# Attention values of one kind stored, the other made on GpSimd; the order of one chunk and three waits changed

## Chip, cores and metric

One core of a Trainium2 chip runs the whole program. The metric is the time of one execution in microseconds (us) of device time; lower is better. Engines are named as in the profile: PE (TensorE), DVE (VectorE), ACT (ScalarE), POOL (GpSimd), SP (SyncE, which here only starts DMAs).

## The reference

Batch 2, sequence 2048, width 256, 16 heads of 16, all in f32. Attention has relative positions: keys and values each get a row of a table of 41, chosen by the clipped distance between query and key.

```
q, k, v = x @ W.T + b                         (for each head)
idx  = clip(pos_k - pos_q, -20, 20) + 20
attn = softmax((q.k + q.rel_k[idx]) / 4)
att  = (attn @ v + sum_k attn * rel_v[idx]) @ Wo.T + bo
x1 = layernorm(x + att)
rw = softmax(mean(x1) @ Wr + br); top 2 experts of 8, weights softmaxed again
y  = layernorm(x1 + sum over 2 experts of w * (gelu(x1 @ W1 + b1) @ W2 + b2)) * gamma + beta
out = layernorm(x1 + y)
```

## The kernel before, in words

Four programs run one after the other, with a barrier between them: `setup` (small tables), `project`, `attention`, `experts`. The change touches the second and third.

**Two kinds of values and keys.** For a key far to the left of its query the table row is `rel_v[0]`, far to the right it is `rel_v[40]`. So the far part of the relative values is folded into the values: kind 0 is v + rel_v[0], kind 1 is v + rel_v[40]. They differ by a constant row of 16 numbers per head. Keys have two kinds in the same way. Only the band near the diagonal is handled apart (the copies `pw` by GpSimd at L1055 and the matmuls of jobs "w", L819).

**project** (L182 to L411) goes through 8 chunks of 512 tokens. PE transposes the chunk (L306) and makes queries and keys (L315) and values (L322) in PSUM. ACT adds biases (L340, L345) and makes the first bf16 part (L351), DVE the rest and the second part (L388, L391), GpSimd the third (L361). DVE adds the value bias for both kinds (L407, `vbias` prepared at L378): 8 operations a chunk. SP stores each chunk: 4 DMAs of queries, 8 of keys (L243), 8 of values (L247: 4 head groups by 2 kinds), and starts the load of the chunk after next between them (L230). Its queue is served in the order in which it is written.

**attention** (L462 to L1186) handles 8 groups (2 batches by 4 head groups). A group has 4 chunks of 512 queries, a chunk has 16 steps, one for each tile of 128 keys, in the order of the hand-written table `ORDER[qc]`. A step is: scores, transposed, of the tile against 512 queries for two pairs of heads (`second`, L849 to L876), exp by ACT (L981), and one step later the product with the values (`values`, L878 to L896, which reads kind 1 for columns before the tile and kind 0 behind it). A tile that lies on the diagonal of the chunk (an own tile: 4 of 16) also takes in the near rows (L863) and corner parts (L873). Its exponentials, and those of the neighbours, are copied into `pw` by GpSimd (`band`, L1049). ACT may run PRB = 4 steps ahead of these copies and of `values`.

Between the three parts of each step PE works on a stream of jobs (`run_job`), 3 to 6 per step by the plans at L614 to L619. "m" is a piece of plain scores for the row maxima of a later chunk (L845, reduced by DVE at L1107 or L1112). "d" is the relative rows of queries (L784, copied by ACT at L959 and written to DRAM). "r" turns the maxima (L808), "w" and "t" finish the outputs of the group before (L819, L829; DVE at L1122 to L1142). All jobs share three PSUM banks, freed by `s_taken`. In chunk 3 of a group (`PLAN_A`) the jobs are the first maxima of the next group, so that group's keys must be loaded over the present ones while chunk 3 runs. SP does it in `load_first` (L698): `NEAR` and `END` are the numbers of steps of chunk 3 after which tiles 0 to 3 of kind 0 (`s_knear`) and tiles 12 to 15 of kind 1 (`s_kend`) are free. `hold` is a wait of SP, ahead of all that stands behind it in its queue.

GpSimd's program for a chunk: take the maxima off the near rows (`take_off`, L1044), the band copies step by step, and, behind step 11, split the corners for the following chunk (`split_corners`, L1018, four operations).

The lines below are those of the profile.

Of the kernel before, what the change touches and what calls it, by code (L numbers as in the profile page):

```python
# [12 lines left out]
P = 128  # L13
# [168 lines left out]
def project(nc, t, x, wq, bq, wk, bk, wv, bv, wo, rel_k, rel_v):  # L182


    with ExitStack() as ctx:  # L185
# [10 lines left out]
        vbias = sb("vbias", [P, 2, H, HD], F32)  # L196
# [5 lines left out]
        vst = sb("vst", [P, 2, NG, 2, TPC, HG, VW], F32)  # L202
# [14 lines left out]
        STORES = 3 * 4 + 2 * NG  # L217
# [7 lines left out]
        def _(sp):  # L225
# [7 lines left out]
            def store(n):  # L233
# [10 lines left out]
                sp.wait_ge(s_vst, 2 * TPC * (n + 1))  # L244
                for hg in range(NG):
                    for kind in range(2):
                        sp.dma_start(t["vp"][b * NG + hg, kind, :, TPC * c:TPC * (c + 1), :].rearrange("p t x -> p (t x)"),  # L247
                                     vst[:, n % 2, hg, kind, :, :, :].rearrange("p t h d -> p (t h d)")
                                     ).then_inc(s_st[n % 2], 16)
# [40 lines left out]
        def _(pe):  # L290
# [9 lines left out]
            for n, b, c in CHUNKS:  # L300
# [17 lines left out]
                if n:  # L318
                    pe.wait_ge(s_vst, 2 * TPC * n)
# [34 lines left out]
        def _(pool):  # L354
            pool.memset(zero[:, :], 0.0).then_inc(s_zero, 1)
            pool.memset(vst[:, :, :, :, :, :, HD:VW].rearrange("p a g v t h o -> p (a g v t h) o"), 1.0).then_inc(s_vinit, 1)
# [8 lines left out]
        def _(dve):  # L365
# [10 lines left out]
            for v in range(2):  # L376
                for h in range(H):
                    ins = dve.tensor_tensor(vbias[:, v, h, :], vrow[:, HD * h:HD * h + HD], rrow[:, v, :], ALU.add)  # L378
# [14 lines left out]
            for n, b, c in CHUNKS:  # L393
# [10 lines left out]
                for tt in range(TPC):  # L404
                    dve.wait_ge(s_v, 2 * n + tt // 2 + 1)
                    for v in range(2):
                        dve.tensor_tensor(vst[:, n % 2, :, v, tt, :, 0:HD],  # L407
                                          ps[:, 6 + tt // 2, E * (tt % 2):E * (tt % 2) + E].rearrange(
                                              "p (g h d) -> p g h d", g=NG, h=HG),
                                          vbias[:, v, :, :].rearrange("p (g h) d -> p g h d", g=NG), ALU.add).then_inc(s_vst, 1)  # L410
# [51 lines left out]
def attention(nc, t):  # L462
# [7 lines left out]
    with ExitStack() as ctx:  # L470
# [25 lines left out]
        (s_v, s_qmid, s_qlast, s_kend, s_knear, s_krest, s_vnear, s_vrest, s_ones, s_job, s_taken, s_mc, s_mready,  # L496
         s_row, s_st, s_exp, s_pv, s_pw, s_oc, s_rcp, s_out, s_pwz, s_seen, s_copied, s_less, s_held,
         s_turned, s_summed) = [sem(n) for n in (
             "v_loaded", "q_mid_loaded", "q_last_loaded", "k_end_loaded", "k_near_loaded", "k_rest_loaded",
             "v_near_loaded", "v_rest_loaded", "ones_ready", "job_done", "job_taken", "max_chain", "max_split",  # L500
# [3 lines left out]
             "rel_turned", "rel_added")]  # L504
# [135 lines left out]
        def _(sp):  # L640
# [6 lines left out]
            def load_v(go, kind, a, e, s):  # L647
                src = (t["vp"][go[1], kind] if isinstance(go[0], int) else
                       t["vp"][bass.ds(go[0] + go[1], 1), kind].rearrange("o p t x -> (o p) t x"))
                first = a // P  # L650
                sp.dma_start(vs[:, kind, v_place(kind, first, first):v_place(kind, e // P, first)], src[:, a // P:e // P, :].rearrange("p t x -> p (t x)")
                             ).then_inc(s, 16)
# [45 lines left out]
            def load_first(go, last):  # L698
# [11 lines left out]
                load_v(go, 1, 0, P * NT, s_v)  # L710
# [8 lines left out]
                load_v(go, 1, P * NT, S, s_vnear)  # L719
                load_v(go, 0, 0, CH, s_vnear)  # L720

            def load_rest(go, last):
                if last:
                    hold(s_st, val(last, NST, NST))
                load_q(go, LQ, QC, s_qlast)
                load_k(go, 0, CH, S, s_krest)
                if last:
                    hold(s_pv, val(last, STEPS, STEPS + PV0))
                load_v(go, 0, CH, S, s_vrest)
# [1047 lines left out]
```

## Time and profile before

| | |
|---|---|
| median of 3 runs | 2705.2 us (2704.5 to 2707.57) |
| the profiled execution | 2706.88 us, of which the profile's span is 2704.8 us |
| projection | about 17 to 180 us |
| attention | about 180 to 2128 us |
| experts | from about 2128 us |
| busy in the span | PE 2396.9, DVE 1835.0, ACT 1317.3, POOL 691.4 us |
| moved by DMA | 219.64 MB |

The span runs from the first instruction to the last; 2.1 us lie around it. The profile's engines can be busy at the same time. "Idle before, releaser" says which instruction or DMA ended an engine's wait. The granted clock (PEclk) is 1.00 at 2.4 GHz and 0.50 at 1.2 GHz.

### The profile page before, as it was taken

To read this page: it belongs to the slowest core of one execution; us is meant where nothing else is said; L and a number is where in the kernel's file an instruction comes from. 1 tells how busy PE (TensorE), PEld (TensorE's weight loads), DVE (VectorE), ACT (ScalarE), POOL (GpSimd) and SP (SyncE) were. 2 spreads that over 40 slices of the span, in tenths; PEclk is the share of its full clock that TensorE was granted. 3 is DMA by queue.
4 is the path that set the end of the run, shared out by engine and by line. 5 is a ranking of instruction groups with operands and counts; after the bars stand their busy time and mean duration, and the time that the engine had idled before them with its cause. 6 is when DMAs were issued, how large, how long until landed. Compare 5 with 4: busy or idle time off the path is not lost. (4 is left out here: it accounts for less than half of the span.)

```text
span 2704.8 us, 44976 instructions
## 1 busy us (share of the span) xinstructions
PE 2396.9 (89%) x16280; PEld 1132.9 (42%) x16280; DVE 1835.0 (68%) x4873; ACT 1317.3 (49%) x1541; POOL 691.4 (26%) x1022
## 2 busy tenths in 40 slices
PE   5838999899999899999989998998999669989998
PEld 3412433433443343343334334343434436656666
DVE  4848887887788788878878887887885343322213
ACT  2512665466466546646654664665467223332232
POOL 1552332322233222323331322333133120000000
PEclk9956999999999999999999999999999879999999
DMA  5875234343423343442334344233421330001000
GB/s 178 276 216 113 66 67 101 68 101 87 89 64 69 83 86 88 96 90 64 71 82 86 76 107 87 69 71 83 86 69 30 77 109 23 9 17 62 8 8 16
DMA packets 459095, 219.64 MB, mean 81 GB/s; under 512 B 246902, under 2 KB 448122, under 8 KB 458874
## 3 DMA queue, kind: packets, MB, share of 16 engines
q1 hardware_dynamic: 367514, 175.71, 27.9%
q10 hardware_dynamic: 91360, 41.05, 5.7%
q8 instruction: 130, 2.13, 0.3%
q14 instruction: 91, 0.75, 0.1%
HBM read 133.22 MB, written 83.02 MB: 80 GB/s over the span
## 5 line engine op out<-in xcount | busy, mean ns | idle before, releaser
L1107 DVE TENSOR_REDUCE mx<-sc_ps 128x1 f32<-128x512 f32 (+5 forms) x2368 | 1257.9, 570 | 292.7 <-PE sc_ps L845 275.2
L981 ACT ACTIVATE pr<-st_ps 128x1024 f32<-128x1024 f32 x1024 | 1000.0, 1022 | 715.3 <-PE st_ps L865 466.9
L845 PE MATMUL sc_ps<-ks,qs 96*128 96x512 bf16 (+3 forms) x2432 | 724.8, 361 | 101.2 <-DMA ks<-k_parts 30.1
L865 PE MATMUL st_ps<-qs,ks 99*128 99x512 bf16 (+3 forms) x2304 | 612.2, 348 | 9.0 <-DMA qs<-mt 4.6
L892 PE MATMUL o_ps<-pr,vs 128*32 128x512 f32 (+4 forms) x5120 | 567.3, 532 | 0.5 <-ACT pr L981 0.5
L1055 POOL COPY pw<-pr 32x128 f32<-32x128 f32 (+3 forms) x752 | 230.0, 306 | 1107.9 <-ACT pr L981 1008.5
L845 PEld LDWEIGHTS sc_ps<-ks,qs 96*128 96x128 bf16 x2432 | 196.7, 97 | 639.3 <-DVE mx L1107 269.0
L865 PEld LDWEIGHTS st_ps<-qs,ks 99*128 99x128 bf16 x2304 | 216.2, 100 | 200.3 <-ACT pr L981 77.8
L1496 PE MATMUL hp_ps<-x1t,w1s 128*128 128x512 f32 x512 | 232.1, 606 | 20.2 <-ACT hid L1572 17.0
L1572 ACT ACTIVATE hid<-hp_ps,b1s 128x512 f32<-128x512 f32 x128 | 86.1, 686 | 273.6 <-PE hp_ps L1496 273.4
L1693 DVE SCALAR_TENSOR_TENSOR y<-op_ps,wb,y 128x256 f32<-128x256 f32 x60 | 24.9, 478 | 280.2 <-PE op_ps L1510 280.2
L1510 PE MATMUL op_ps<-w2s,hid 128*128 128x256 f32 x960 | 212.5, 383 | 0.0
L1112 DVE CUSTOM_DVE_ANT_0 near<-sc_ps,near 128x160 f32<-128x160 f32 (+1 forms) x704 | 204.3, 290 | 0.0
L1510 PEld LDWEIGHTS op_ps<-w2s,hid 128*128 128x128 f32 x960 | 184.4, 192 | 32.4 <-issue 7.6
L892 PEld LDWEIGHTS o_ps<-pr,vs 128*32 128x32 f32 x5120 | 113.1, 110 | 175.2 <-issue 122.3
L959 ACT ACTIVATE band_rows<-sc_ps 128x332 f32<-128x332 f32 (+1 forms) x215 | 110.0, 512 | 144.9 <-PE sc_ps L784 135.2
L1044 POOL TENSOR_TENSOR near<-near,mneg 128x2048 f32<-128x2048 f32 x32 | 115.4, 3607 | 207.0 <-PE sc_ps L819 178.0
L1496 PEld LDWEIGHTS hp_ps<-x1t,w1s 128*128 128x128 f32 x512 | 97.1, 194 | 141.5 <-issue 108.4
L863 PE MATMUL st_ps<-ident,near 128*128 128x128 f32 x512 | 142.8, 279 | 2.3 <-ACT pr L981 0.7
L784 PE MATMUL sc_ps<-line,qs 96*128 96x166 bf16 x528 | 77.9, 248 | 40.0 <-PEq L185 29.6
L1414 POOL TENSOR_TENSOR xbeta<-x,rows 128x256 f32<-128x256 f32 x32 | 27.2, 883 | 318.7 <-DVE z L1609 318.7
L873 PEld LDWEIGHTS st_ps<-pick,cparts 96*128 96x128 bf16 x960 | 73.1, 97 | 36.5 <-issue 2.4
(153 smaller groups left out, 1675.1 us busy)
## 6 DMA issues: line engine op xcount, KB each, us to landing
near<-skewed_rows SPq DMA_DIRECT2D x32, 1280.0 KB, 7.2
skewed_rows<-band_rows ACTq DMA_DIRECT2D x98, 220.5 KB, 2.9
skewed_rows<-band_rows ACTq DMA_DIRECT2D x117, 147.0 KB, 2.0
k_parts<-parts SPq DMA_DIRECT2D x64, 192.0 KB, 3.4
qs<-q_parts SPq DMA_DIRECT2D x192, 64.0 KB, 2.6
ks<-k_parts SPq DMA_DIRECT2D x144, 64.0 KB, 2.4
ks<-k_parts SPq DMA_DIRECT2D x48, 192.0 KB, 6.4
v_ones<-vst SPq DMA_DIRECT2D x64, 136.0 KB, 2.3
```

Source lines behind the costliest of these rows:

```text
L845: mm = pe.matmul(bank[:, a - lo:e - lo], qs[0:KR, qc, h, q0:q0 + P], ks[0:KR, kind, h, a:e], start=(i == 0), stop=True, skip_group_check=True)
L863: mm = pe.transpose(st[:, h, place:place + P], near[:, qc % 2, row + kt, HP:HP + P], ident[:, :])
L865: mm = pe.matmul(st[:, h, a - CH * qc:e - CH * qc], ks[:, kind, h, P * kt:P * kt + P], qs[:, qc, h, a - CH * qc:e - CH * qc], start=(i == ...
L892: mm = pe.matmul(ops[HP * h:HP * h + HP, a - CH * qc:e - CH * qc], vs[:, kind, place:place + HP], pr[:, n % PRB, h, a - CH * qc:e - CH * q ...
L959: act.activation(band_rows[:, i, 0:n, :].rearrange("p n w -> p (n w)"), sc[:, at % RING, 0:RW * n], ACT.Copy).then_inc(s_copied, 1)
L981: act.activation(pr[:, n % PRB, 2 * pair:2 * pair + 2, :], st[:, 2 * pair:2 * pair + 2, :], ACT.Exp).then_inc(s_exp, 1)
L1044: pool.tensor_tensor(own, own, mneg[:, :].unsqueeze(2).to_broadcast([P, HG * TPC, P]), ALU.add).then_inc(s_less, 1)
L1055: pool.tensor_copy(pw[a:e, :, lo:lo + m], pr[a:e, n % PRB, :, lo - CH * qc:lo - CH * qc + m]).then_inc(s_pw, 1)
L1107: ins = dve.tensor_reduce(mx[:, row, place:place + 1], bank[:, a:e], AX.X, ALU.max)
L1112: ins = dve.tensor_tensor_reduce(part, bank[:, a:e], part, 1.0, LOWEST, ALU.add, ALU.max, mx[:, row, place:place + 1])
L1496: mm = pe.matmul(hp[:, f % 2, :], w1s[:, k, kk, P * f:P * f + P], x1t[:, b, kk, CH * c:CH * (c + 1)], start=(kk == 0), stop=(kk == KE - 1))
L1510: mm = pe.matmul(op[:, k, i // 2, E * (i % 2):E * (i % 2) + E], hid[:, m % 2, f, P * i:P * i + P], w2s[:, k, f, :], start=(f == 0), stop=( ...
```

## The change

Of the diff, hunks that only rename semaphores or change shapes and counts with them are left out. Values: `vbias`, `vst` and the DRAM buffer `vp` lose the kind; only kind 1 is computed, stored and loaded. A row `turnv` holds rel_v[0] - rel_v[40] (and 0 for the column of ones). In chunk 0 of each group GpSimd adds it to the loaded kind 1 and writes kind 0, tiles 0 to 3 at step 1, tiles 4 to 11 and 12 to 15 at step 10. PE waits for these (`s_vmade`) where it waited for the loads.

Waits and order: `ORDER[3]` has the own tiles 12 to 15 at steps 4 to 7, behind tiles 0 to 3, so `NEAR` becomes 4 (from 5) and `END` 8 (from 9). The corner split stands behind step 8 instead of 11. The last value load of a group and its hold are gone from `load_rest`. In job "t" DVE frees the PSUM bank after the addition instead of after the product, and the store of the outputs waits on a semaphore of its own (`s_ready`).

```diff
@@ -193,13 +193,13 @@
         rrow = sb("rrow", [P, 2, HD], F32)
-        vbias = sb("vbias", [P, 2, H, HD], F32)
+        vbias = sb("vbias", [P, H, HD], F32)
         xn = sb("xn", [P, 2, TPC, E], F32)
...
         parts = sb("parts", [P, 2, 3, PARTS, KE, CH], BF16)
-        vst = sb("vst", [P, 2, NG, 2, TPC, HG, VW], F32)
+        vst = sb("vst", [P, 2, NG, TPC, HG, VW], F32)
         ps = ctx.enter_context(nc.psum_tensor("proj_ps", [P, 8, CH], F32))
@@ -241,12 +241,10 @@
                             sp.dma_start(dst.rearrange("a p t -> p a t"), src).then_inc(s_st[n % 2], 16)
-                sp.wait_ge(s_vst, 2 * TPC * (n + 1))
+                sp.wait_ge(s_vst, TPC * (n + 1))
                 for hg in range(NG):
-                    for kind in range(2):
-                        sp.dma_start(t["vp"][b * NG + hg, kind, :, TPC * c:TPC * (c + 1), :].rearrange("p t x -> p (t x)"),
-                                     vst[:, n % 2, hg, kind, :, :, :].rearrange("p t h d -> p (t h d)")
-                                     ).then_inc(s_st[n % 2], 16)
+                    sp.dma_start(t["vp"][b * NG + hg, :, TPC * c:TPC * (c + 1), :].rearrange("p t x -> p (t x)"),
+                                 vst[:, n % 2, hg, :, :, :].rearrange("p t h d -> p (t h d)")).then_inc(s_st[n % 2], 16)
 
@@ -373,9 +371,10 @@
             chain.link(dve, dve.tensor_scalar(bias[:, 2, :], bcol[:, 1, :], rcol[:, 1:2], None, ALU.add))
-            for v in range(2):
-                for h in range(H):
-                    ins = dve.tensor_tensor(vbias[:, v, h, :], vrow[:, HD * h:HD * h + HD], rrow[:, v, :], ALU.add)
+            dve.memset(t["turnv"][:, HD:VW], 0.0)
+            dve.tensor_tensor(t["turnv"][:, 0:HD], rrow[:, 0, :], rrow[:, 1, :], ALU.subtract)
+            for h in range(H):
+                ins = dve.tensor_tensor(vbias[:, h, :], vrow[:, HD * h:HD * h + HD], rrow[:, 1, :], ALU.add)
             ins.then_inc(s_bias, 1)
@@ -403,11 +402,10 @@
                     dve.wait_ge(s_v, 2 * n + tt // 2 + 1)
-                    for v in range(2):
-                        dve.tensor_tensor(vst[:, n % 2, :, v, tt, :, 0:HD],
-                                          ps[:, 6 + tt // 2, E * (tt % 2):E * (tt % 2) + E].rearrange(
-                                              "p (g h d) -> p g h d", g=NG, h=HG),
-                                          vbias[:, v, :, :].rearrange("p (g h) d -> p g h d", g=NG), ALU.add).then_inc(s_vst, 1)
+                    dve.tensor_tensor(vst[:, n % 2, :, tt, :, 0:HD],
+                                      ps[:, 6 + tt // 2, E * (tt % 2):E * (tt % 2) + E].rearrange(
+                                          "p (g h d) -> p g h d", g=NG, h=HG),
+                                      vbias[:, :, :].rearrange("p (g h) d -> p g h d", g=NG), ALU.add).then_inc(s_vst, 1)
             split(B * NC - 1)
@@ -515,7 +513,7 @@
                  [0, 7, 1, 8, 2, 9, 3, 10, 4, 11, 5, 12, 6, 13, 14, 15],
-                 [0, 1, 12, 2, 3, 13, 14, 4, 15, 11, 5, 6, 7, 8, 9, 10]]
+                 [0, 1, 2, 3, 12, 13, 14, 15, 4, 11, 5, 6, 7, 8, 9, 10]]
         NEAR = ORDER[QC - 1].index(TPC - 1) + 1
@@ -644,12 +642,10 @@
 
-            def load_v(go, kind, a, e, s):
-                src = (t["vp"][go[1], kind] if isinstance(go[0], int) else
-                       t["vp"][bass.ds(go[0] + go[1], 1), kind].rearrange("o p t x -> (o p) t x"))
+            def load_v(go, a, e, s):
                 first = a // P
-                sp.dma_start(vs[:, kind, v_place(kind, first, first):v_place(kind, e // P, first)], src[:, a // P:e // P, :].rearrange("p t x -> p (t x)")
-                             ).then_inc(s, 16)
+                sp.dma_start(vs[:, 1, v_place(1, first, first):v_place(1, e // P, first)],
+                             t["vp"][sum(go), :, first:e // P, :].rearrange("p t x -> p (t x)")).then_inc(s, 16)
 
@@ -716,21 +712,17 @@
                     hold(s_pv, val(last, STEPS, QT * LQ + max(END, NEAR) + PV0))
-                load_v(go, 1, P * NT, S, s_vnear)
-                load_v(go, 0, 0, CH, s_vnear)
+                load_v(go, P * NT, S, s_vend)
 
...
                 load_k(go, 0, CH, S, s_krest)
-                if last:
-                    hold(s_pv, val(last, STEPS, STEPS + PV0))
-                load_v(go, 0, CH, S, s_vrest)
 
...
 
-                sp.wait_ge(s_taken, val(go, NJ, NJ + (AT_B + JB.index(JWT[-1]) + 1 if sum(go) < B * NG - 1 else AT_A + len(JWT))))
+                sp.wait_ge(s_ready, val(go, QC, QC))
                 dst = (t["att"][go[1]] if isinstance(go[0], int) else
@@ -883,9 +874,10 @@
                 if n == ORDER[0].index(0):
-                    pe.wait_ge(s_vnear, val(go, 32, 32))
+                    pe.wait_ge(s_vend, val(go, 16, 16))
+                    pe.wait_ge(s_vmade, val(go, 3, 1))
                 if n == QT:
-                    pe.wait_ge(s_vrest, val(go, 16, 16))
+                    pe.wait_ge(s_vmade, val(go, 3, 3))
                 for i, (a, e, kind) in enumerate(column_pieces(kt, qc)):
@@ -1057,12 +1049,43 @@
 
+            def make_values(go, first, end, made):
+
+                a, e = v_place(0, first, first), v_place(0, end, first)
+                c, f = v_place(1, first, first), v_place(1, end, first)
+                per_head = lambda ap: ap.rearrange("p (x d) -> p x d", d=VW)
+                shift = t["turnv"][:, :].unsqueeze(1).to_broadcast([P, (end - first) * HG, VW])
+                pool.tensor_tensor(per_head(vs[:, 0, a:e]), per_head(vs[:, 1, c:f]), shift, ALU.add).then_inc(s_vmade, 1)
+                pool.wait_ge(s_vmade, val(go, 3, made))
+                pool.sem_inc(s_seen, 1)
+
+            def make_near_values(go):
+                if sum(go):
+                    pool.wait_ge(s_pv, val(go, STEPS, PV0 - QT + max(END, NEAR)))
+                    pool.sem_inc(s_seen, 1)
+                pool.wait_ge(s_v, val(go, 16, 16))
+                pool.sem_inc(s_seen, 1)
+                make_values(go, 0, TPC, 1)
+
+            def make_other_values(go):
+                if sum(go):
+                    pool.wait_ge(s_pv, val(go, STEPS, PV0))
+                    pool.sem_inc(s_seen, 1)
+                make_values(go, TPC, NT, 2)
+                pool.wait_ge(s_vend, val(go, 16, 16))
+                pool.sem_inc(s_seen, 1)
+                make_values(go, NT, QT, 3)
+
             def chunk(go, qc, following):
...
                         band(go, QT * qc + i)
-                    if i == 11 and following:
+                    if qc == 0 and i == 1:
+                        make_near_values(go)
+                    if qc == 0 and i == 10:
+                        make_other_values(go)
+                    if i == 8 and following:
                         split_corners(*following)
@@ -1136,11 +1159,12 @@
                                       w2[:, :].rearrange("p (q h d) -> p q h d", q=TPC, h=HG)[:, :, :, 0:HD],
-                                      ALU.add).then_inc(s_summed, 1)
+                                      ALU.add).then_inc(s_taken, 1)
                     dve.wait_ge(s_rcp, val(go, QC, n + 1 - QC))
-                    dve.wait_ge(s_summed, val(go, QC, n + 1 - QC))
-                    ins = dve.tensor_tensor(out, out, rcp[:, TPC * n:TPC * n + TPC, :].unsqueeze(3).to_broadcast([P, TPC, HG, HD]),
-                                            ALU.mult)
+                    dve.wait_ge(s_taken, val(go, NJ, at + 1))
+                    dve.tensor_tensor(out, out, rcp[:, TPC * n:TPC * n + TPC, :].unsqueeze(3).to_broadcast([P, TPC, HG, HD]),
+                                      ALU.mult).then_inc(s_ready, 1)
+                    return
                 ins.then_inc(s_taken, 1)
```

How the rows of two engines stand. The first place is PE in chunk 3 of the first group, behind the values of step 0, whose matmuls wait for the output bank. Names: `sc_ps` are the job banks, `st_ps` the scores, `near` the near rows of an own tile, `o_ps` the values' product. Before:

```order
L892 MATMUL o_ps<-pr,vs 32x512 [waits o_copied,exp_done]
L892 MATMUL o_ps<-pr,vs 32x512 x3
L845 MATMUL sc_ps<-ks,qs 128x512 [waits job_taken]
L863 MATMUL st_ps<-ident,near 128x128 [waits max_taken_off,exp_done]
L865 MATMUL st_ps<-qs,ks 128x384
L863 MATMUL st_ps<-ident,near 128x128
L865 MATMUL st_ps<-qs,ks 128x384
L873 MATMUL st_ps<-pick,cparts 128x32 x2
L784 MATMUL sc_ps<-line,qs 128x166 [waits job_taken]
```

And in the change:

```order
L884 MATMUL o_ps<-pr,vs 32x512 [waits o_copied,exp_done]
L884 MATMUL o_ps<-pr,vs 32x512 x3
L836 MATMUL sc_ps<-ks,qs 128x512 [waits job_taken]
L856 MATMUL st_ps<-qs,ks 128x512 [waits exp_done]
L856 MATMUL st_ps<-qs,ks 128x512
L775 MATMUL sc_ps<-line,qs 128x166 [waits job_taken]
```

The own tile's scores have left step 2, and a plain tile stands there; the jobs stay at their steps. The second place is POOL in chunk 0 of a later group, between the copies of step 7 and those of step 11. Before, without a split there:

```order
L1055 COPY pw<-pr 64x4x32 [waits band_copied]
L1055 COPY pw<-pr 32x4x32 [waits band_copied]
L1055 COPY pw<-pr 32x4x32 [waits band_copied,exp_done]
L1055 COPY pw<-pr 96x4x32 [waits band_copied]
L1055 COPY pw<-pr 128x4x64 [waits band_copied]
```

And in the change:

```order
L1047 COPY pw<-pr 32x4x32 [waits band_copied]
L1016 CAST cparts<-side 96x2x16x32 [waits band_copied,side_loaded]
L1019 TENSOR_TENSOR side<-side,cparts 64x1024 [waits corner_split]
L1023 CAST cparts<-side 64x2x16x32 [waits corner_split]
L1027 TENSOR_TENSOR cparts<-side,cparts 32x2x16x32 [waits corner_split]
L1047 COPY pw<-pr 32x4x32 [waits corner_split,exp_done]
...
L1047 COPY pw<-pr 32x4x32 [waits band_copied]
L1058 TENSOR_TENSOR vs<-vs,turnv 128x544 [waits band_copied,pv_done]
L1058 TENSOR_TENSOR vs<-vs,turnv 128x272 [waits first_kind_made,v_end_loaded]
L1047 COPY pw<-pr 32x4x32 [waits first_kind_made,exp_done]
```

The split stands in front of the copies of step 9, and the two additions in front of those of step 11.

## Rows read from the trace of the kernel before

**Rows 1.** The page, busy time of each engine and its share of the span.
```profile
PE 2396.9 (89%) x16280; PEld 1132.9 (42%) x16280; DVE 1835.0 (68%) x4873; ACT 1317.3 (49%) x1541; POOL 691.4 (26%) x1022
```

**Rows 2.** Table by stretch: length, then each engine's busy us, PEclk, DMA share, GB/s.
```profile
17.00:180.00 163.00, 104.21 (x336) 61.58 (x336) 106.38 (x159) 60.10 (x81) 67.21 (x26) 0.85 0.82 252
105.60:120.20 14.60, 13.35 (x40) 7.45 (x40) 12.61 (x16) 7.34 (x10) 8.21 (x3) 0.88 0.91 283
150.00:180.00 30.00, 1.08 (x6) 0.60 (x4) 11.38 (x13) 1.77 (x2) 8.18 (x3) 0.56 0.90 260
940.00:1177.00 237.00, 219.07 (x1756) 91.42 (x1751) 193.27 (x520) 135.38 (x153) 68.43 (x114) 0.97 0.38 83
```

**Rows 3.** SP's queue in the projection (start us, us, engine, line, issues).
```profile
56.25 2.66 SPq L243 DMA_DIRECT2D q_parts<-parts  x4
...
109.08 4.45 SPq L247 DMA_DIRECT2D v_ones<-vst  x8
...
175.94 2.40 SPq L247 DMA_DIRECT2D v_ones<-vst  x5
```

**Rows 4.** Waits of PE and ACT in attention: us in total, times, longest.
```profile
PE sc_ps L845 <- DMA ks<-k_parts: 30.1, 14, 3.5
PE sc_ps L845 <- DVE on L1142: 19.1, 22, 1.1
ACT pr L981 <- POOL pw L1055: 19.6, 18, 1.3
```

**Rows 5.** Chunk 3 of the third group: PE and SP's queue in order of time.
```profile
901.04 2.70 SPq L178 DMA_DIRECT2D ks<-k_parts  x6
901.36 1.06 PE L892 MATMUL o_ps<-pr,vs 128*32 128x512 f32 x8
907.62 0.38 PE L845 MATMUL sc_ps<-ks,qs 96*128 96x512 bf16 x1 [2.56 <-DMA ks<-k_parts]
907.92 1.91 PE L892 MATMUL o_ps<-pr,vs 128*32 128x512 f32 x8
919.49 3.31 SPq L178 DMA_DIRECT2D ks<-k_parts  x6
924.71 0.38 PE L845 MATMUL sc_ps<-ks,qs 96*128 96x512 bf16 x1 [2.86 <-DMA ks<-k_parts]
```

**Rows 6.** Projection's DVE and PE: timeline, groups by line, one source (ns min/median/max).
```profile
32.58 2.82 DVE L378 TENSOR_TENSOR vbias<-vrow,rrow 128x16 f32<-128x16 f32 x32
L306 PE MATMUL proj_ps<-ident,xn 128*128 128x128 f32 x48 | 7.4, 303 | 8.6 <-DMA xn<-in_L_attn_hidden_states 8.6
L407 DVE TENSOR_TENSOR vst<-proj_ps,vbias 128x256 f32<-128x256 f32 x56 | 19.6, 416 | 7.0 <-PE proj_ps L322 5.2 <-DMA v_ones<-vst 1.8
L391 DVE CAST parts<-rest x24: 694/2500/2508, 52.4 to 159.2; 128x1024 bf16<-128x1024 f32 x24
```

**Rows 7.** Table by stretch: chunks 2 and 3 of the third group.
```profile
826.70:879.80 53.10, 49.59 (x372) 19.71 (x371) 44.78 (x123) 34.10 (x39) 17.22 (x29) 1.00 0.39 84
879.80:941.50 61.70, 54.09 (x373) 20.63 (x373) 44.69 (x125) 34.04 (x38) 16.97 (x28) 0.94 0.37 90
```

**Rows 8.** Table by stretch, the 4 us behind a key wait (two of 14 rows).
```profile
924.71:928.71 4.00, 4.00 (x26) 1.48 (x27) 1.45 (x3) 1.36 (x2) 1.32 (x2) 0.57 0.12 36
...
1862.30:1866.30 4.00, 4.00 (x43) 2.38 (x47) 2.71 (x12) 0.99 (x2) 1.55 (x5) 1.00 0.13 41
```

**Rows 9.** DVE beside the take-off, and L1142 as a source (ns min/median/max).
```profile
960.26 0.66 DVE L1107 TENSOR_REDUCE mx<-sc_ps 128x1 f32<-128x512 f32 x1
L1142 DVE TENSOR_TENSOR on<-on,rcp x32: 424/426/1200, 485.0 to 2127.4; 128x256 f32<-128x256 f32 x32
```

**Rows 10.** POOL in order of time, and a group by line.
```profile
959.60 3.61 POOL L1044 TENSOR_TENSOR near<-near,mneg 128x2048 f32<-128x2048 f32 x1 [25.08 <-PE sc_ps L819]
981.11 0.29 POOL L1055 COPY pw<-pr 96x128 f32<-96x128 f32 x1 [17.90 <-ACT pr L981]
L1027 POOL TENSOR_TENSOR side<-side,cparts 64x1024 f32<-64x1024 f32 x32 | 68.0, 2126 | 5.8 <-POOL cparts L1024 5.8
```

More of the change, by code:

```diff
@@ L216, in project @@
         CHUNKS = [(b * NC + c, b, c) for b in range(B) for c in range(NC)]
-        STORES = 3 * 4 + 2 * NG
+        STORES = 3 * 4 + NG
         B_LOADS = 16 * (5 + 2 * P // HD)
@@ L318, in _ @@
                 if n:
-                    pe.wait_ge(s_vst, 2 * TPC * n)
+                    pe.wait_ge(s_vst, TPC * n)
                 for tt in range(TPC):
@@ L355, in _ @@
             pool.memset(zero[:, :], 0.0).then_inc(s_zero, 1)
-            pool.memset(vst[:, :, :, :, :, :, HD:VW].rearrange("p a g v t h o -> p (a g v t h) o"), 1.0).then_inc(s_vinit, 1)
+            pool.memset(vst[:, :, :, :, :, HD:VW].rearrange("p a g t h o -> p (a g t h) o"), 1.0).then_inc(s_vinit, 1)
             for n, b, c in CHUNKS:
@@ L495, in attention @@
         ops = ctx.enter_context(nc.psum_tensor("o_ps", [P, CH], F32))
-        (s_v, s_qmid, s_qlast, s_kend, s_knear, s_krest, s_vnear, s_vrest, s_ones, s_job, s_taken, s_mc, s_mready,
+        (s_v, s_qmid, s_qlast, s_kend, s_knear, s_krest, s_vend, s_vmade, s_ones, s_job, s_taken, s_mc, s_mready,
          s_row, s_st, s_exp, s_pv, s_pw, s_oc, s_rcp, s_out, s_pwz, s_seen, s_copied, s_less, s_held,
-         s_turned, s_summed) = [sem(n) for n in (
+         s_turned, s_ready) = [sem(n) for n in (
              "v_loaded", "q_mid_loaded", "q_last_loaded", "k_end_loaded", "k_near_loaded", "k_rest_loaded",
-             "v_near_loaded", "v_rest_loaded", "ones_ready", "job_done", "job_taken", "max_chain", "max_split",
+             "v_end_loaded", "first_kind_made", "ones_ready", "job_done", "job_taken", "max_chain", "max_split",
              "max_rows", "st_done", "exp_done", "pv_done", "band_copied", "o_copied", "recip_done",
@@ L503, in attention @@
              "rows_copied", "max_taken_off", "load_held",
-             "rel_turned", "rel_added")]
+             "rel_turned", "outputs_ready")]
         s_near = [sem(f"near_loaded{i}") for i in range(2)]
@@ L709, in load_first @@
                     hold(s_pv, val(last, STEPS, QT * LQ + PV0))
-                load_v(go, 1, 0, P * NT, s_v)
+                load_v(go, 0, P * NT, s_v)
                 if last:
@@ L743, in _ @@
             load_q(first, 2, LQ, s_qmid)
-            load_v(first, 1, 0, P * NT, s_v)
-            load_v(first, 1, P * NT, S, s_vnear)
-            load_v(first, 0, 0, CH, s_vnear)
+            load_v(first, 0, P * NT, s_v)
+            load_v(first, P * NT, S, s_vend)
             load_rest(first, None)
@@ L1741, in program @@
             "side": dram("side_rows", [2, HG * TPC, P, SIDE], F32),
-            "vp": dram("v_ones", [B * NG, 2, P, QT, HG * VW], F32),
+            "vp": dram("v_ones", [B * NG, P, QT, HG * VW], F32),
+            "turnv": sb("turnv", [P, VW], F32),
             "att": dram("attended", [B * NG, S, GD], F32),
```

## The prediction

> **What bounds the kernel now.** I read first the split of the span by engine: TensorE (PE) is busy 2396.9 us, 89% of the span, VectorE 1835.0, ScalarE 1317.3, GpSimd 691.4 [rows 1]. That is an average over three programs, so the second view is a table by stretch [rows 2]. The projection (17 to 180 us) has PE at 104 of 163 us and the DMA engines at 0.82; a group of four heads in attention (940 to 1177 us) has PE at 219 of 237 us, VectorE at 193, GpSimd at 68; the experts behind it the change does not touch. The third view is SP's queue in the projection [rows 3]: it issues DMAs back to back from 56.25 us until the last store's issue ends at 175.94 + 2.40 = 178.3 us, chunk after chunk, and PE has long stopped: from 150 to 180 us it is busy 1.1 us [rows 2]. So the projection ends when SP's queue is empty. The fourth view is the list of PE's waits in the attention stretch [rows 4]: 30.1 us for keys in 14 waits, and 19.1 us for the last VectorE step of the outputs. The fifth places the key waits [rows 5]: both lie in chunk 3 of a group, whose job plan works on the next group's first maxima.
>
> **Projection.** 32 of the 64 value stores go. SP spends 4.45 us on eight of them [rows 3], 0.556 us each, so 32 x 0.556 = 17.8 us leave a queue that has no gap. Half of the 32 small bias sums go, 1.4 of the 2.82 us in front of the first copies [rows 6]; a memset and a subtraction of the same size (0.17 us) come in: about 1.1 us earlier. Of the eight 0.416 us sums per chunk [rows 6] four go; in chunk 0 some 0.5 us of that is ahead of the first store. If SP stays the bound the stage shrinks by 17.8 + 1.1 + 0.5 = 19.4 us.
> What is late next is PE with its tail. PE waited 8.6 us for inputs whose load sat behind the stores [rows 6]; it is busy 13.35 of a chunk's 14.6 us, part of that at 1.2 GHz [rows 2], so it could run a chunk in 13 us or less. PE now ends near 151 us; less 8.6 and 1.1 us it ends at 141.3. Behind it are four value sums (1.7), three splits of 1.2 + 2.5 us on VectorE (11.1; the 2.5 is the median cast [rows 6]), GpSimd's last part (2.1), four key stores (3.0) and four value stores (2.2): 161.4, against 178.3, 16.9 us less. I take **17 us**. The bounds: 19.4 above; below, 10, if VectorE (12.6 of 14.6 us busy in a chunk [rows 2], less 1.7) delays PE by 1 us in seven chunks.
> The rows speak for the queue, with the DMA engines close behind: 0.91 busy at 283 GB/s in one chunk [rows 2]. The Trainium skill (DMA: Bandwidth & Descriptors, "Issuing engines are not separate DMA queues") says that the time a sequencer takes to start a DMA is usually small beside the transfer. By that rule the bytes would count: 32 x 136 KB at 283 GB/s is 15.7 us, and the sum would be about 1 us smaller; the trace has both nearly full and cannot part them.
>
> **Key waits in attention.** `ORDER[3]` puts tiles 0 to 3 at steps 0 to 3 and tiles 12 to 15 at steps 4 to 7, so NEAR falls from 5 to 4 and END from 9 to 8: both key loads are released one step earlier, and a step is 53.1 / 16 = 3.3 us [rows 7]. The near load was issued at 901.04 and PE resumed at 907.62, having asked at 905.06 [rows 5]. Issued at 897.7 it lands near 904.3: 0.7 us to spare. SP's queue has nothing between its value load and this one but the hold. The end load was issued at 919.49, PE resumed at 924.71 and had asked at 921.85; 3.3 us earlier leaves 0.4 us. I take 28 of the 30.1 us.
> A second part comes with them. In the 4 us behind 12 of the 14 key waits the granted clock is 0.50 to 0.62 and PE gets through 23 to 26 matmuls; behind the other two, the shortest waits (1.3 and 1.4 us), it is 1.00 with 43 matmuls [rows 8]. The same eight value matmuls take 1.91 us at 1.2 GHz and 1.06 us at 2.4 GHz [rows 5]. A granted clock of 0.57 over 4 us is 3.4 us at half speed, which costs 1.7 us, 12 times; 20 us. Together 48, but part will be lost to the next limits, the three score banks and VectorE. A check is chunk 3 against chunk 2 of the same group: 373 and 372 matmuls, 44.7 and 44.8 us of VectorE, yet 61.7 against 53.1 us [rows 7]; 60.5 us, 7.4 more, is chunk 3 in the groups beside it, and 7.4 x 7 = 52 us is the upper bound. The lower is the near waits alone, shortened by half, about 8 us. I take **42 us**, 6.0 in each of the seven groups that have such a chunk.
>
> **Outputs.** PE's bank is now free after the sum, not after the product: 0.42 us earlier, 1.19 us where GpSimd runs beside it [rows 9]. But VectorE runs almost without a gap there (a transpose, a reciprocal, a sum, a product and a maximum for each output job), so PE then waits for it elsewhere. The 19.1 us bound the gain, 0 is the floor; **3 us**.
>
> **Values on GpSimd.** Three additions per group, 272 + 544 + 272 elements a partition. The nearest rows, 3.61 us for 2048 elements and 2.1 us for 1024 [rows 10], give 1.9 to 2.3 us, 8 x 2.3 = 18 us if all were exposed. They are hidden: the first stands behind the take-off that ends at 963.2 us, and its reader is the values matmul of step 5, whose exponentials GpSimd begins to copy at 981.1 us [rows 10]; the other two are needed by chunk 1, six steps (20 us) on. Queued behind them are band copies, and behind these ScalarE, which may run four steps ahead. Corner splitting (6.4 us: two operations of 2.1 us [rows 10], two of half that) moves from step 11 to step 8, in front of a band copy that ScalarE needs four steps, 13 us, later; taken with 1.4 us for the additions it stays hidden. Its side rows are loaded at a chunk's start.
> Beside a GpSimd operation VectorE is slower: the cast of 1024 elements takes 2.50 instead of 0.69 us, the output product 1.19 instead of 0.42 us [rows 6, 9]. The maximum over scores in PSUM is not: 0.66 us beside the take-off [rows 9]. So the new additions cost at most 0.8 us per group; I put **2 us** against the change. The Trainium skill (GPSIMD Engine Reference, "8. Key points") says that GpSimd shares its SBUF interfaces with VectorE and that they contend when VectorE has two SBUF inputs or a two-port mode. That is the rule against this change; the trace agrees, with the two pairs of durations above.
> Two value loads and one hold fewer per group on SP, own tiles that now stand together (the same matmuls in another order) and the store of the outputs on its own semaphore: nothing. SP mostly waits for others in attention.
>
> **Sum.** 17 + 42 + 3 - 2 = 60 us off the profiled execution's 2706.9 is 2646.9. The median of the runs shown is 1.7 us lower, so **2645 us**.
>
> **Rivals.**
> *The key waits stay* (chance 0.13): an earlier load meets traffic that is still in flight. For it: the near rows and queries of the coming chunk are loaded just ahead of it in the same queue. Against it: the mean DMA share of a group is 0.38 [rows 2], and halving the wait already takes away most low-clock stretches. Then 17 + 3 - 2 = 18 us: 2687.
> *The projection gives nothing back* (0.08), because VectorE or GpSimd takes the queue's place, or the 1.2 GHz stretch that begins in PE's idle time (0.56 from 150 to 180 us [rows 2]) lasts longer by what was won: 43 us: 2662.
> *GpSimd's queue becomes the bound, slower than before* (0.09): the split at step 8 and the additions make a band copy late, ScalarE's exponential waits for its buffer, PE for its scores. For it: 18 waits of ScalarE on band copies, each about 1 us, already exist [rows 4]. Against: GpSimd is busy 17 of 53 us in a chunk [rows 7]. At one lost step of 3.3 us in each of 31 chunks it costs 102 us: 2747; it outweighs the rest from 1.9 us per chunk.
> *The change does little* (0.05), the one-step lead being eaten by own tiles that now stand together and the stores' time by the DMA engines: within 5 us of 2705.
> The forecast itself has 0.65.
>
> **How the numbers follow.** The forecast's own range is 2624 to 2668: its terms at 19, 52 and 10 us and nothing against give 2624, at 12, 25 and 0 they give 2668. With the first two rivals inside, the range is **2622 to 2688**, leaving out the two last. A difference under 0.2% (5.4 us) can't be told from none. Faster: 0.65 + 0.13 + 0.08 + 0.01 = 0.87; the same 0.04; slower 0.09.
>
> **What would show it.** Right: SP's last store in the projection near 162 us; attention's first matmul near 164; no wait of PE for keys over 1 us; chunk 3 near 55 us; granted clock 1.00 behind it; each new GpSimd addition under 1.1 us and no wait of PE for it. Wrong: PE waiting for keys as before; a stage before attention that still ends after 170 us; ScalarE waits on band copies beyond 20 us in all.

## The result, and the profile after

The changed kernel takes 2606.8 us (median of 5 runs, 2602.9 to 2610.9), the kernel before 2707.6 beside it (5 runs). The ratio is 0.9633, 95% interval 0.9614 to 0.9652: 99 us less. The forecast was 2645 in a range of 2622 to 2688: the direction was right, the gain was under-forecast by some 39 us, and the result lies below the range. The profiled execution took 2606.84 us with a span of 2604.9, against 2706.88 and 2704.8.

The page, busy time of each engine in the kernel after:

```profile
PE 2358.8 (91%) x16280; PEld 1121.2 (43%) x16280; DVE 1777.4 (68%) x4827; ACT 1316.4 (51%) x1541; POOL 713.9 (27%) x1046
```

TensorE is 38 us less busy with the same 16280 matmuls [rows 1], since fewer of them ran at 1.2 GHz; the rest of the 99 us was idle time. The table by stretch of the kernel after, with the columns of [rows 2]: the projection, the same 14.6 us inside it, and chunks 2 and 3 of the third group:

```profile
17.00:165.00 148.00, 99.45 (x346) 60.53 (x346) 94.42 (x113) 59.97 (x83) 69.50 (x27) 0.88 0.82 248
105.60:120.20 14.60, 13.77 (x51) 8.80 (x50) 13.54 (x13) 9.13 (x13) 10.06 (x4) 1.00 0.86 265
781.00:832.70 51.70, 49.62 (x373) 19.68 (x371) 43.16 (x123) 34.11 (x39) 17.20 (x30) 1.00 0.45 86
832.70:886.30 53.60, 50.42 (x373) 19.70 (x373) 44.28 (x124) 34.05 (x38) 14.57 (x28) 1.00 0.46 101
```

Chunk 3 now takes 53.6 us where it took 61.7 [rows 7], at a granted clock of 1.00. SP's queue at the end of the projection and at the start of attention (start, us):

```profile
151.58 6.50 SPq L243 DMA_DIRECT2D k_parts<-parts  x8
158.12 2.08 SPq L246 DMA_DIRECT2D v_ones<-vst  x4
162.58 5.54 SPq L178 DMA_DIRECT2D ks<-k_parts  x12
```

The last value store's issue ends at 160.2 us, 18.1 us earlier than in [rows 3]. The longest waits of PE for VectorE with what is left of its wait for keys, and the wait of ScalarE for band copies, over the whole span (us in total, times, longest):

```profile
PE sc_ps L836 <- DVE mx L1130: 26.8, 85, 0.7
...
PE sc_ps L836 <- DVE mx L1135: 12.6, 45, 1.1
PE sc_ps L836 <- DVE on L1160: 10.6, 21, 0.6
...
PE sc_ps L836 <- DMA ks<-k_parts: 2.1, 2, 1.2
```

```profile
ACT pr L973 <- POOL pw L1047: 25.1, 22, 1.7
```

Of PE's waits for keys, 30.1 us in 14 waits in [rows 4], 2.1 us in two waits are left. Nearly gone too is a second row, which [rows 4] does not show and which stood above it in the same view of the kernel before:

```profile
PE sc_ps L808 <- DVE mparts L1154: 32.2, 23, 2.4
```

`L808` is the matmul of the "r" job that closes a chunk: PE turns the maxima, which VectorE has split into three bf16 parts, so that they can go into the next chunk's queries. 32.2 us in 23 waits for VectorE's last small operation, as much as the keys. The prediction did not price it. In the kernel after, 2.4 us of it are left, one wait at the very start.

### The profile page after: what moved, and what is told of

The parts are those of the page before. It is cut to its first block and busy times, and to the rows that moved or that the text cites. A ratio compares the mean times of both kernels' runs of the same rounds, so it can differ in the third digit from the quotient of the medians.

```text
span 2604.9 us, 44953 instructions
## 1 busy us (share of the span) xinstructions
PE 2358.8 (91%) x16280; PEld 1121.2 (43%) x16280; DVE 1777.4 (68%) x4827; ACT 1316.4 (51%) x1541; POOL 713.9 (27%) x1046
## 3 DMA queue, kind: packets, MB, share of 16 engines
q8 instruction: 130, 2.13, 0.4%
## 5 line engine op out<-in xcount | busy, mean ns | idle before, releaser
L836 PE MATMUL sc_ps<-ks,qs 96*128 96x512 bf16 (+3 forms) x2432 | 713.3, 357 | 71.4 <-DVE mx L1130 26.8
L856 PE MATMUL st_ps<-qs,ks 99*128 99x512 bf16 (+3 forms) x2304 | 606.1, 345 | 10.4 <-ACT pr L973 4.8
L884 PE MATMUL o_ps<-pr,vs 128*32 128x512 f32 (+4 forms) x5120 | 553.2, 521 | 0.4 <-ACT pr L973 0.4
L1520 PE MATMUL hp_ps<-x1t,w1s 128*128 128x512 f32 x512 | 232.2, 606 | 20.8 <-ACT hid L1596 16.9
```

The costliest lines, as they stand in the source:

```text
L836: mm = pe.matmul(bank[:, a - lo:e - lo], qs[0:KR, qc, h, q0:q0 + P], ks[0:KR, kind, h, a:e], start=(i == 0), stop=True, skip_group_check=True)
L856: mm = pe.matmul(st[:, h, a - CH * qc:e - CH * qc], ks[:, kind, h, P * kt:P * kt + P], qs[:, qc, h, a - CH * qc:e - CH * qc], start=(i == ...
L884: mm = pe.matmul(ops[HP * h:HP * h + HP, a - CH * qc:e - CH * qc], vs[:, kind, place:place + HP], pr[:, n % PRB, h, a - CH * qc:e - CH * q ...
L1520: mm = pe.matmul(hp[:, f % 2, :], w1s[:, k, kk, P * f:P * f + P], x1t[:, b, kk, CH * c:CH * (c + 1)], start=(kk == 0), stop=(kk == KE - 1))
```

## The second wait: five small operations beside the corner split

The timeline of the kernel before, at the end of a chunk 0 (start, us; VectorE's five operations of `split_rows`, two of GpSimd's corner split, PE's matmul):

```profile
1006.33 0.25 DVE L1150 TENSOR_REDUCE mneg<-mx 128x16 f32<-128x96 f32 x1
...
1006.62 0.17 DVE L1151 CAST mparts<-mneg 128x16 bf16<-128x16 f32 x1
...
1006.78 2.12 POOL L1027 TENSOR_TENSOR side<-side,cparts 64x1024 f32<-64x1024 f32 x1 [0.18 <-POOL cparts L1024]
1006.83 2.11 DVE L1152 TENSOR_TENSOR mrest<-mneg,mparts 128x16 f32<-128x16 f32 x1
...
1008.97 0.17 DVE L1153 CAST mparts<-mrest 128x16 bf16<-128x16 f32 x1
1009.07 1.03 POOL L1031 CAST cparts<-side 64x1024 bf16<-64x1024 f32 x1 [0.17 <-POOL side L1027]
1009.18 0.95 DVE L1154 TENSOR_TENSOR mparts<-mrest,mparts 128x16 bf16<-128x16 f32 x1
...
1010.28 0.29 PE L808 MATMUL sc_ps<-identb,mparts 128*16 128x128 bf16 x2 [2.14 <-DVE mparts L1154]
```

Three of the five take 0.17 to 0.25 us. The subtraction that starts at 1006.83, 0.05 us behind a GpSimd operation, takes 2.11 us and ends at 1008.94, 0.04 us after that operation. The next one that is caught, at 1009.18, takes 0.95 us and ends at 1010.13, 0.03 us after GpSimd's cast. Then PE goes on, 2.14 us late. As a source, over all 32 chunks (ns min/median/max):

```profile
L1152 DVE TENSOR_TENSOR mrest<-mneg,mparts x32: 174/176/2111, 238.1 to 2068.1; 128x16 f32<-128x16 f32 x32
```

The median is that of a free operation because each chunk catches others of the five. In attention the trace of the kernel before has 47 such operations of 0.3 us or more (lines 1151 to 1154: 16, 7, 17 and 7); each of them overlaps an operation of the corner split and ends 0.02 to 0.05 us after it. The end of a chunk 0 in the kernel after:

```profile
950.81 0.25 DVE L1174 TENSOR_REDUCE mneg<-mx 128x16 f32<-128x96 f32 x1
951.09 0.17 DVE L1175 CAST mparts<-mneg 128x16 bf16<-128x16 f32 x1
951.30 0.17 DVE L1176 TENSOR_TENSOR mrest<-mneg,mparts 128x16 f32<-128x16 f32 x1
...
951.51 0.17 DVE L1177 CAST mparts<-mrest 128x16 bf16<-128x16 f32 x1
951.72 0.17 DVE L1178 TENSOR_TENSOR mparts<-mrest,mparts 128x16 bf16<-128x16 f32 x1
...
952.54 0.28 PE L799 MATMUL sc_ps<-identb,mparts 128*16 128x128 bf16 x2
```

The corner split is over by then, all four operations that follow the reduction take 0.17 us, and PE's matmul starts without a wait for them. The reduction (one operand from SBUF) is never slower in the kernel before: 253 to 255 ns, though in 16 of the 32 chunks it lies wholly inside the 2.1 us operation.

The Trainium skill (SBUF — State Buffer, "Who interferes with whom") says that VectorE and GpSimd share one pair of ports, for which a VectorE operation in a two-port mode or with two SBUF inputs contends, that whoever issues first holds it for the whole instruction, and that the other blocks fully instead of slowing down. The ends 0.04 us apart agree with it. So a 0.17 us operation costs whatever is left of the GpSimd operation that it meets, up to 2.1 us here [rows 10].

The two pairs of durations in the prediction are such waits too, and not a slowing by a factor. Here are the cast of 2.50 instead of 0.69 us behind GpSimd's third part, and the product of 1.19 instead of 0.42 us, which lies beside the take-off that ends at 963.21 [rows 10]:

```profile
53.19 3.03 POOL L361 TENSOR_TENSOR parts<-rest,parts 128x1024 bf16<-128x1024 f32 x1 [34.61 <-DVE parts L391]
54.27 2.50 DVE L391 CAST parts<-rest 128x1024 bf16<-128x1024 f32 x1
```

```profile
962.30 1.19 DVE L1142 TENSOR_TENSOR on<-on,rcp 128x256 f32<-128x256 f32 x1
```

All 16 slow casts end 0.55 us after GpSimd's operation, and all seven slow products 0.28 us after it.

## Experiments

The theory put to the test: of the 99 us, the place of the corner split is a third, by taking these waits of VectorE off the path (the chain theory below). The rival is the prediction's own reading, in which the split's place is worth nothing, so that the surplus comes from key waits worth twice as much, or from the values. A difference in us is taken from the ratio to the kernel before, times 2707.6; one interval is about 5 us to either side, and about 7 for the difference of two ratios. Low-clock stretches are those of 3.4 to 10 us at the lower level (1.2 GHz) between 300 and 2000 us of a span, counted in the trace's record of the granted clock: 23 in the kernel before (85 us together), 6 in the one after (20 us); each is taken to cost half its length. Rows and counts come from one execution of each kernel, which can lie off its median: 8 us below it with the order alone, 7 below with the release alone, 10 above with the values alone, 7 above with the order put back, 11 to 12 below with the additions changed.

**The split alone, in the kernel before.**

```diff
-                    if i == 11 and following:
+                    if i == 8 and following:
```

> The kernel before, with one number changed: GpSimd splits the corners at step 8 of a chunk instead of step 11. Chain theory: in the kernel before, the five small VectorE operations that turn the maxima into three parts (0.17 to 0.25 us each when alone) ran beside the corner split and took up to 2.1 us each, and PE waited 32.2 us in 23 waits for the last of them; 13 low-clock stretches of 3.4 us stood behind such waits, at 1.7 us each 22 us. So 32 to 54 us less than before: 2653 to 2676, and no such wait left, key waits still 30 us. Rival (the place of the split costs nothing, as the prediction had it, and the key waits were worth twice what it gave them): 2707 within 5.

Measured: 2667.2 us, ratio 0.9843 (0.9822 to 0.9863), 42 us less. No operation of the chain is caught, of PE's waits for it only the first of the run is left, and the keys are waited for as before (a source, then rows of PE's waits):

```profile
L1152 DVE TENSOR_TENSOR mrest<-mneg,mparts x32: 174/175/177, 238.9 to 2028.1; 128x16 f32<-128x16 f32 x32
```

```profile
PE sc_ps L845 <- DMA ks<-k_parts: 31.6, 14, 3.2
...
PE sc_ps L808 <- DVE mparts L1154: 2.4, 1, 2.4
```

18 low-clock stretches are left (68 us): five went, not the 13 that the expectation counted. 30 us of waits and half of 17 us is 38, as much as the span of this execution shrank. The rival falls: one number, moved by three steps, is worth 42 us.

**The order alone, in the kernel before.**

```diff
-                 [0, 1, 12, 2, 3, 13, 14, 4, 15, 11, 5, 6, 7, 8, 9, 10]]
+                 [0, 1, 2, 3, 12, 13, 14, 15, 4, 11, 5, 6, 7, 8, 9, 10]]
```

> The kernel before, with the new row of ORDER for chunk 3 alone (both key loads released one step earlier). Chain theory: key waits of 30.1 us and 12 low-clock stretches go, 42 us as predicted (bounds 30 to 50): 2658 to 2678, waits of PE for the parts of the maxima stay near 32 us. Rival (the key waits were worth what attention gained in all, 82 us): 2625.

Measured: 2656.7 us, ratio 0.9810 (0.9793 to 0.9826), 51 us less: not 82, but the prediction's upper bound of 52 and not its 42, and 1.3 us below the range expected here. Of the key waits 2.7 us are left, the chain's waits stand where they were, and PE waits 4.6 us more for the product:

```profile
PE sc_ps L808 <- DVE mparts L1154: 32.2, 23, 2.4
...
PE sc_ps L845 <- DVE on L1142: 23.7, 28, 1.1
...
PE sc_ps L845 <- DMA ks<-k_parts: 2.7, 4, 0.9
```

Only 4 low-clock stretches are left (14 us). 27.4 us of waits less these 4.6, and half of 71 us, would be 58; the span of this execution shrank by 57.9.

**The split put back, in the changed kernel** (the first diff, reversed).

> The changed kernel with the corner split put back to step 11. Chain theory: the slow chain returns, PE waits for it 20 to 32 us again, low-clock stretches with it: 2630 to 2660. Rival (the place of the split costs nothing): 2607 within 5.

Measured: 2640.8 us, ratio 0.9744 (0.9723 to 0.9765), 30 us above the changed kernel. PE's waits:

```profile
PE sc_ps L799 <- DVE mparts L1178: 31.5, 23, 2.4
```

**The order put back, in the changed kernel** (the second diff, reversed).

> The changed kernel with the old row of ORDER for chunk 3: the key waits come back alone. If the parts of the change simply add up, this is the kernel before with the split at step 8 (2667) less what the values gave alone (24): 2643, 34 above the changed kernel. If low-clock stretches are what the parts share, the waits of 30 us bring 12 to 20 such stretches at 1.7 us with them, 50 to 64 us: 2659 to 2673, and the trace has that many more stretches than the changed kernel's 6 in attention.

Measured: 2648.2 us, ratio 0.9778 (0.9762 to 0.9795), 39 us above the changed kernel, between the two cases. PE waits 33.7 us for keys again, in 14 waits; there are 13 low-clock stretches (58 us), 7 and 38 us more than in the changed kernel. Half of the 38 us is 19, and with 31.6 us more of waits that makes 51; the two profiled spans differ by 47.9, the medians by less.

**The values alone**: the changed kernel with old order, old split and the old release of the outputs' bank.

> The changed kernel with the old order of chunk 3, the old place of the corner split and the old release of an output's bank: what is left of the change is that one kind of values is projected, stored and loaded and GpSimd makes the other. Chain theory: the projection's 18 us and nothing else: 2685 to 2692, attention as in the kernel before. Rival (fewer loads on SP's queue and less DMA traffic also shorten the key waits, which explains the surplus): below 2675. Rival (the additions cost what the projection wins): 2700 or more.

Measured: 2685.6 us, ratio 0.9908 (0.9890 to 0.9926), 25 us less than before. Both waits of attention are back at full size:

```profile
PE sc_ps L799 <- DVE mparts L1177: 31.7, 23, 2.4
PE sc_ps L836 <- DMA ks<-k_parts: 31.0, 14, 3.3
```

Attention's first matmul stands at 162.9 us against 180.7, 17.8 us earlier. Two loads and a hold fewer on SP's queue do not shorten the key waits, and that rival falls. 17.8 of the 25 us have a place; for the rest (2 to 12 us by the interval of 20 to 30) no row is known.

**The release of the outputs' bank alone, in the kernel before.**

```diff
-                                      ALU.add).then_inc(s_summed, 1)
+                                      ALU.add).then_inc(s_taken, 1)
```

> The kernel before, with the bank of an output job released by the sum instead of the product, and the store of the outputs on a semaphore of its own. The prediction gave it 3 us, with 0 and 19 as ends: 2704 to 2707, and PE's 19.1 us of waits for the product fall to about 10, replaced in part by waits for the maxima behind it. Rival (these waits carried low-clock stretches too): 2695 or less.

Measured: 2706.2 us, ratio 1.0002 (0.9987 to 1.0017): nothing. In place of the row of 19.1 us [rows 4] PE waits 7.0 us for the sum, 5.7 us in job "w" (L829) for a maximum, a row that the kernel before does not have, and 4.7 us more for the maxima in job "m", the next thing on VectorE (25.5 instead of 20.8 us):

```profile
PE sc_ps L845 <- DVE mx L1107: 25.5, 80, 0.7
...
PE sc_ps L845 <- DVE on L1137: 7.0, 13, 0.6
```

**GpSimd's additions left out in the seven later groups, or all made twice**, in the changed kernel. The edit shown is the first; the second makes each addition again behind a wait for the first one.

```diff
+                if sum(go) == 0:
                     pool.tensor_tensor(...).then_inc(s_vmade, 1)
+                else:
+                    pool.sem_inc(s_vmade, 1)
```

> The changed kernel with GpSimd's additions made in the first group only; the seven later groups read the first kind of values of the first group, so that part of the output is another computation. The additions are busy 21.6 us in all. Theory (hidden, as the prediction had it): the same time within 4 us. Rival (GpSimd's queue or the shared port passes part of them on to ScalarE or VectorE): 8 us or more below the changed kernel.

> The changed kernel with each of GpSimd's additions made twice, the second behind a wait for the first: 21.6 us and some waits more on GpSimd. Theory (hidden with room to spare): within 5 us of the changed kernel. Rival (the queue is near its limit): 10 us or more above it, with longer waits of ScalarE for band copies than 25 us in all.

Measured: left out 2606.5 us, ratio 0.9628 (0.9612 to 0.9644); made twice 2608.1, ratio 0.9637 (0.9621 to 0.9653); the changed kernel has 0.9633. No cost of the additions shows beyond the intervals, and none of another 21.6 us of them. ScalarE's waits for band copies are 24.2, 26.0 and 25.1 us.

**Order and split together, in the kernel before.**

> The kernel before, with the new row of ORDER and the split at step 8, nothing else. Alone, by the ratios, the order gave 51 us and the split 43. If the two add up: 94 less, 2613. If they share low-clock stretches (attention has 85 us of them before, 68 with the split moved, 14 with the new order, so that only some 65 to 71 us are there to be won, at half their length): 74 to 90 less, 2617 to 2633; the changed kernel less the 20 to 25 us of the values gives 2627 to 2632.

Measured: 2622.3 us, ratio 0.9680 (0.9662 to 0.9698), 87 us less, where the single edits add to 94. These two edits are most of the change's gain, and neither touches a value. What the values and the release add on top is 13 us by these ratios, with an interval of about 7 to either side, against 25 for the values alone.

**The split at step 10, and at step 6, in the changed kernel.**

> The changed kernel with the corner split at step 10, one step earlier than in the kernel before. Theory (a small VectorE operation with both ends in SBUF ends only when the GpSimd operation beside it does): the split then starts some 3.3 us earlier against the chain of maxima, so that only its last operation still meets the chain: PE's waits for the parts of the maxima 8 to 16 us in all instead of 31, the time 8 to 18 us above the changed kernel: 2615 to 2625. Rival (what matters is where the split stands in GpSimd's queue, before or after the band copies of step 10 and 11, and not what it lies beside): 2607 or 2638.

> The changed kernel with the corner split at step 6. Theory: the chain of maxima is already free at step 8, so nothing more is to be won there: within 4 us of the changed kernel, waits of ScalarE for band copies 20 to 30 us. Rival (an earlier split meets other VectorE operations or delays band copies): 6 us or more above it.

Measured: step 10 2607.7 us, ratio 0.9628 (0.9610 to 0.9646); step 6 2602.7, ratio 0.9608 (0.9585 to 0.9631). Neither can be told from the changed kernel. The expectation of 2615 to 2625 for step 10 was a miss, and 2607 is one of the two numbers that its rival had named (only the place in GpSimd's queue matters). The traces speak for the neighbour all the same: with the split at steps 11, 10 and 8, PE waits 31.5, 4.1 and 2.4 us for the chain, while the waits of ScalarE for band copies, by which the queue would act, are 30.2, 27.0 and 25.1 us. At step 10 the split still meets the chain in places (one operation of 2.06 us, most of 0.6 to 0.9), as its first cast shows:

```profile
L1175 DVE CAST mparts<-mneg x32: 174/175/908, 220.6 to 1967.9; 128x16 bf16<-128x16 f32 x32
```

But PE waits for it only 4.1 us in 4 waits, not 8 to 16. In chunk 0 of the changed kernel the chain ends at 951.89 us and PE's matmul comes at 952.54, 0.65 us later, where 0.15 us is the least when PE waits for the chain. So there is 0.5 us of slack. At step 10 a chain that is 0.58 us longer makes PE wait for 0.00 to 0.03 us, and one that is 0.86 us longer for 0.29. The cost is not proportional to the overlap; it starts where the slack ends. Step 6 wins nothing further that can be measured.

## Why the prediction was too small

- **Projection, 17 us: the size was right, the next limit was not.** Attention's first matmul stands at 162.8 us (forecast near 164) against 180.7: 17.9 us. SP's last store ended at 160.2 (forecast near 162). But the sum had taken 17 instead of 19.4 because PE with its tail would come next, at 161.4, and they did not (PE's last matmuls and GpSimd's last part):

```profile
131.65 3.62 PE L320 MATMUL proj_ps<-wt,xt 128*128 128x256 f32 x16
...
145.32 2.12 POOL L359 TENSOR_TENSOR parts<-rest,parts 128x1024 bf16<-128x1024 f32 x1 [0.63 <-DVE parts L390]
```

  PE ended at 135.3 us, not at 141.3, and SP's queue stayed the bound. It now waits 4.3 instead of 2.3 us for GpSimd's third part, in small gaps behind the first store, which is about what is missing from 19.4 us. That 17 came out is in part luck. By the rule that starting a DMA is usually small beside the transfer (the Trainium skill, DMA: Bandwidth & Descriptors, "Issuing engines are not separate DMA queues") the bytes would count, which put the gain about 1 us lower, near 16, an estimate; the runs do not part the two. With the values alone the total gained 25 us, with everything else already in place 13; the intervals meet at 20, the mean is 19, near the 18 us that the traces show.
- **Key waits, 42 us: mechanism right, size low when alone.** 28 of 30.1 us are gone, as forecast; one of the two waits left is of 1.2 us, where none over 1 us was forecast. Chunk 3 takes 53.6 us (forecast near 55) at a clock of 1.00. The near load is the first of the issues in the row below, 18.0 us into a chunk that starts at 832.7, against 21.2 us in [rows 5] and [rows 7]: one step earlier.

```profile
850.70 16.64 SPq L178 DMA_DIRECT2D ks<-k_parts  x12
```

  Alone the edit gave 51 us, out of the changed kernel it takes 39. The upper bound of 52 was right.
- **Outputs, 3 us: nothing**, for the reason that the term itself gave: PE then waits for VectorE elsewhere.
- **Additions, 2 us against: no cost that can be measured.** Left out, they change the ratio by 0.0005, 1.4 us, well inside the interval. They take 0.72 and 1.26 us where each was to stay under 1.1 (ns min/median/max), and 21.6 us in all against 15 to 18.

```profile
L1058 POOL TENSOR_TENSOR vs<-vs,turnv x24: 716/724/1260, 225.3 to 1857.0; 128x272 f32<-128x272 f32 x16, 128x544 f32<-128x544 f32 x8
```

- **Corner split moved to step 8, "it stays hidden", valued at nothing: this is the step that failed.** It was worth 42 us alone and 30 us in the changed kernel, which is about the size of the miss (39 us). I asked what the split delays in its new place (the band copies behind it in GpSimd's queue, and ScalarE behind these) and found nothing, which was right. I did not ask what it delayed in its old place, on an engine that waits for no semaphore of it. The contention was in the prediction, with its two pairs of durations, but only as a price of what was added; what is moved away gives it back.
- **The rivals.** The key waits did not stay; the projection did give its time back; GpSimd's queue did not become the bound. Its sign was to be waits of ScalarE on band copies beyond 20 us in all. They are 25.1 us, and that sign pointed at nothing: the kernel before with the new order alone, without additions and with the old split, has them too:

```profile
ACT pr L981 <- POOL pw L1055: 25.7, 23, 1.3
```

- **What the parts share.** Alone they give 25 + 51 + 42 + 0 = 118 us, together 99. One thing they share are the low-clock stretches: the order alone takes away 71 us of them, the split 17, everything together 65, so that 23 us are counted twice, at half their length 12. This is an estimate, from executions of which the one with the order alone lies 8 us below its median. The values alone have 26 stretches, 96 us, in an execution 10 us above its median. The rest of the 19 us lies within the intervals of four ratios, about 5 us each, and stays open.

## What to carry to other kernels

When an edit moves work of GpSimd, list what VectorE does beside it in the old place as well as in the new one, and look at minimum and maximum of VectorE's small operations: 0.174 against 2.111 us on 16 elements was no work here, it was a neighbour's operation being waited for, and no semaphore showed it. Take the full list of the bottleneck engine's waits into the sum, not only those that the change is meant for: the second wait of 32 us stood in the row above the one that was priced. And a wait of the engine at the path can cost the clock behind it on top of itself, but each stretch of clock can be won only once, however many waits lead up to it.

## What was not expected of the hardware

The slow operations of the chain end 0.02 to 0.05 us after the GpSimd operation that they meet, in all 47 cases; they are not slowed by a factor. It held for casts with one input (f32 to bf16) and for subtractions with two, not for the reduction beside them.

Whether the clock falls behind a wait depends on more than that wait. The kernel before has seven waits of 2.13 or 2.14 us for the chain, in chunk 0 of each later group, and behind six of them stands a low-clock stretch. With the key waits nearly gone and these seven unchanged, it stands behind three, in one execution of each kernel. The 4 us behind the wait, kernel before and kernel with the new order (the columns of [rows 2]):

```profile
1010.28:1014.28 4.00, 4.00 (x17) 1.14 (x18) 2.63 (x6) 0.00 (x0) 3.46 (x3) 0.57 0.04 7
```

```profile
752.39:756.39 4.00, 4.00 (x28) 1.15 (x28) 3.77 (x8) 1.59 (x2) 3.46 (x3) 1.00 0.02 3
1443.93:1447.93 4.00, 4.00 (x17) 1.19 (x18) 2.54 (x6) 0.00 (x0) 3.45 (x3) 0.58 0.02 3
```

At 0.57 PE gets through 17 matmuls, at 1.00 through 28. The order alone took away 19 stretches: the 12 that stood behind key waits [rows 8], three of the six behind these seven waits, and elsewhere the number fell from five to one. What decides it beyond this was not tried.
